# Order of the last encoder store and the first query input's high parts on ScalarE

**Trace summary.** The page is one execution under the profiler, slowest core; times in us unless marked ns, Lnnn a source line. Parts: engine busy times, 40 slices in busy tenths (PEclk is TensorE's granted clock), DMA queues, the critical chain, the costliest instruction groups (busy, mean ns, idle before and its releaser), DMA issues.

```text
span 3037.6 us, 35011 instructions
## 1 busy us (share of the span) xinstructions
PE 2995.1 (99%) x13054; PEld 2279.8 (75%) x13054; DVE 1262.2 (42%) x1717; ACT 1052.6 (35%) x1313; POOL 1044.8 (34%) x526
## 2 busy tenths in 40 slices
PE   9999999999999999999999999999999999999998
PEld 7878888888888888887878888888888744444443
DVE  3140001410014100131048888865233259999962
ACT  2131111331113211133167887853434222222232
POOL 4434444464444444446431211243333511111110
PEclk9999999999999999999999999999999999999999
DMA  4333333253332333325420110134222411111420
GB/s 175 104 97 121 121 111 102 94 175 128 111 100 94 128 120 110 99 98 170 129 83 28 45 38 28 56 93 150 80 86 76 167 35 42 56 52 45 156 76 0
DMA packets 145840, 287.02 MB, mean 94 GB/s; under 512 B 10961, under 2 KB 85969, under 8 KB 144466
## 3 DMA queue, kind: packets, MB, share of 16 engines
q1 hardware_dynamic: 105602, 259.31, 26.5%
q10 hardware_dynamic: 39120, 26.38, 2.7%
q0 software_dynamic: 1024, 0.07, 0.1%
HBM read 240.10 MB, written 45.62 MB: 94 GB/s over the span
## 4 chain that ended last, share of the span: by engine, by line
PE 93%; DVE 5%; issue 1%; ACT 1%; POOL 0%; DMA 0%; ACTq 0%; POOLq 0%
PE ps L315 24%; PE ps L316 24%; PE ps L317 24%; PE ps L1724 14%; PE ps L1664 2%; PE ps L1825 1%; PE ps L1798 1%; DVE hT_hi L1063 1%; DVE hT_lo L1065 1%; PE ps L1837 0%; DVE g_t L1331 0%; DVE u_t L1204 0%; PE ps L1531 0%; PE ps L1785 0%; PE ps L1769 0%
## 5 line engine op out<-in xcount | busy, mean ns | idle before, releaser
L930 POOL TENSOR_TENSOR w_lo<-raw,w_hi 128x1024 fp32r<-128x1024 f32 x272 | 654.3, 2406 | 835.8 <-ACT w_hi L538 723.0
L538 ACT ACTIVATE w_hi<-raw 128x1024 fp32r<-128x1024 f32 x224 | 237.5, 1060 | 929.3 <-PE ps L317 925.1
L315 PE MATMUL ps<-hT_hi,w_lo 128*128 128x512 f32 x1024 | 404.5, 395 | 8.9 <-DVE hT_lo L1065 4.9
L315 PE MATMUL ps<-w_hi,x_lo 128*128 128x512 f32 x1024 | 399.5, 390 | 3.9 <-POOL w_lo L930 3.9
L316 PE MATMUL ps<-w_lo,x_hi 128*128 128x512 f32 x1024 | 399.3, 390 | 0.0
L317 PE MATMUL ps<-w_hi,x_hi 128*128 128x512 f32 x1024 | 399.2, 390 | 0.0
L317 PE MATMUL ps<-hT_hi,w_hi 128*128 128x512 f32 x1024 | 398.7, 389 | 0.0
L316 PE MATMUL ps<-hT_lo,w_hi 128*128 128x512 f32 x1024 | 398.7, 389 | 0.0
L1120 DVE TENSOR_SCALAR stage<-ps,colt 128x512 f32<-128x512 f32 x64 | 48.1, 751 | 607.2 <-PE ps L317 597.2
L1087 DVE TENSOR_TENSOR h<-ps,b1row 128x512 f32<-128x512 f32 x64 | 39.7, 683 | 619.0 <-PE ps L317 619.0
L315 PEld LDWEIGHTS ps<-hT_hi,w_lo 128*128 128x128 f32 x1024 | 192.3, 188 | 54.2 <-DVE hT_lo L1065 12.3
(11 more groups left out here) (183 smaller groups left out, 4896.9 us busy)
## 6 DMA issues: line engine op xcount, KB each, us to landing
raw<-in_w_units SPq DMA_DIRECT2D x272, 512.0 KB, 3.5
raw<-s_T SPq DMA_DIRECT2D x64, 512.0 KB, 4.6
s_T<-stage ACTq DMA_DIRECT2D x64, 256.0 KB, 2.3
at_T<-out_st SPq DMA_DIRECT2D x64, 256.0 KB, 2.3
at_t<-at_T SPq DMA_DIRECT2D x32, 512.0 KB, 3.3
raw<-in_x_units SPq DMA_DIRECT2D x24, 512.0 KB, 4.0
sup_d<-st SPq DMA_DIRECT2D x6, 768.0 KB, 3.7
b1row<-in_b ACTq DMA_DIRECT2D x16, 256.0 KB, 3.6
```

The source lines that it names most:

```text
L315: pe.matmul(out, ll, rh, start=start, stop=False)
L538: act.activation(w_hi[u_slot(u, static)][:, :], raw[static % RAW][:, :], ACT.Identity).then_inc(hi_done, 1)
L930: pool.tensor_tensor(lo, raw[slot][:, :].rearrange("p (k b) -> p k b", k=2) if len(lo.shape) == 3 else raw[slot][:, :], hi.bitcast(F32), A ...
```

**Old kernel.**

| what | value |
|---|---|
| median time of three runs | 3041.03 us |
| time of the profiled execution | 3039.46 us |
| its span, first to last instruction | 3037.6 us |
| TensorE matmul busy | 2995.1 us (99%) |
| VectorE, ScalarE, GpSimd busy | 42%, 35%, 34% |
| TensorE's share of the chain that ended last | 93% |
| mean granted TensorE clock | 0.996 of full speed |
| loads `raw<-s_T`, 512 KB, issue to landing | 4.6 us (median) |

**Computes.**

```python
def enc(W1, b1, g, be, W2, b2):
    h = jax.nn.gelu(_ln(x @ W1.T + b1, g, be), approximate=False)
    return (h @ W2.T + b2).reshape(Bsz, N, D)
sr = enc(er_W1, er_b1, er_g1, er_be1, er_W2, er_b2)
si = enc(ei_W1, ei_b1, ei_g1, ei_be1, ei_W2, ei_b2)
qr = heads(sr @ Wq_r.T + bq_r)
qi = heads(si @ Wq_i.T + bq_i)
kr = heads(sr @ Wk_r.T + bk_r)
ki = heads(si @ Wk_i.T + bk_i)
```

**Patch.** The last store of the second encoder in the second half is taken out of the encoder loop and issued behind `high_s(0, 0)`. The wait for the last use of the weights in front of `high_s(0, 0)` goes. The wait for the last transpose stays.

```diff
--- before.py
+++ after.py
@@ -638,8 +638,6 @@
                                 store_s(og * 4 - 1, og - 1, KD - 1)
                             else:
                                 store_s(og * 4 + q - 1, og, q - 1)
-                    if e == 1 and half == HALVES - 1:
-                        store_s(OC - 1, N - 1, KD - 1)
 
             def high_s(t, slot):
                 for e in range(2):
@@ -681,8 +679,8 @@
                         act.activation(mag[:, :, :], mag[:, :, :], ACT.Exp, scale=HD ** -0.5).then_inc(exp_done, 1)
 
             act.wait_ge(tr_done, 4 * KH)
-            act.wait_ge(w_used, CREDIT_W + 4 * U_PASS)
             high_s(0, 0)
+            store_s(OC - 1, N - 1, KD - 1, 1, HALVES - 1)
             score_tile(0, 0, first=True)
             with act.Fori(0, 3) as i:
                 score_tile(2 * i + 1, 1)
```

**Predicted.** TensorE was taken to set the end, with 93% of the span. The tenth projection matmul was to start 5.4 us earlier, 3.75 us from the stop and about 1.7 us from clock and second wait: 3035.6 us, range 3033.5 to 3038.2.

**Effect.**

| what | before | after |
|---|---|---|
| median of 22 runs each | 3041.40 us | 3035.43 us |
| lowest to highest | 3038.80 to 3043.53 us | 3033.97 to 3039.12 us |
| time of the profiled execution | 3039.46 us | 3038.84 us |
| its span | 3037.6 us | 3036.9 us |
| TensorE's wait ahead of the first projection | 4.7 us | 0.9 us |

The account below looks back on a forecast made before the run.

Parts of the forecast that it names:

- The stop: TensorE's 4.68 us wait between the second encoder and the first query projection; the change takes 3.75 us off it.
- GpSimd's pace: GpSimd makes the low parts at 1.24 us each: eight in 9.92 us from 1528.21, ending near 1538.2.
- The last raw buffer: Input for ScalarE's early reads: freed at 1528.21, its data lands 4.6 us later, near 1532.8, early enough.
- The clock: First projection matmuls: full clock instead of 0.50 until 1543.97, together with a second small wait, gives about 1.7 us.
- Nothing behind competes: Behind the first projections TensorE is busy in all of the following 40 us, so the gain should last.
- The strongest way to the other side: ScalarE's reads stall on a late raw buffer, holding last store and mask; TensorE waits some 6 us: 3042 us; slower 0.04.

**Why the prediction was right, and where its sum was loose.**

The prediction was 3035.6 us for the likeliest case, within 0.2% of before; measured were 3035.43 us, 5.97 us less than before. The main cause is the one it named: before, ScalarE made the high parts (rounded copies) of the first query input only behind the last eviction and its store, so GpSimd's first two low parts (what the rounding left over) were late and TensorE stopped for 4.7 us. After, all high parts are made by 1533.35, ahead of the last eviction at 1535.60, and TensorE's stop is 0.9 us. That the time was met to 0.2 us is in part luck: the prediction took 5.4 us off 3041.03 us, the median of three runs, where the 22 runs have 3041.40 us and the gain was 5.97 us.

**The stop.** The prediction took 3.75 us off it, down to the eviction and a handover of 0.15 us from its end to the first matmul. From the start of the last eviction to the first projection matmul it was 4.65 us and is 0.85 us: 3.80 us. The handover took 0.10 us. Both edits are needed: with only the wait for the weights dropped the kernel took 3040.49 us (ratio 0.9999), with only the store moved 3040.30 us (0.9997), neither to be told from before. With the wait dropped alone the first matmul came 4.63 us behind the start of the eviction, as before; with the store moved alone 3.40 us, as the wait for the weights ends with the last encoder matmul.

**GpSimd's pace.** Eight low parts in 9.92 us from 1528.21 were to end near 1538.2; they took 10.00 us from 1528.22. The prediction took 1.24 us for each from the length of the group of eight, and not the 1.30 us that a single record shows. The Trainium skill, page "Perfetto Trace Analysis", section "GPSIMD Engine Instruction", says to time such instructions by the spacing of their starts and not by the reported duration; the trace agrees, 8 x 1.30 us being 10.4 us where 9.9 to 10.0 us passed.

**The last raw buffer.** It was to land near 1532.8 us; ScalarE went on at 1532.19. There was time for either.

**The clock.** The prediction gave about 1.7 us to "the clock together with a second small wait". The sum is right: the tenth matmul came 5.40 us earlier, 1.60 us beyond the stop. But the two are not two costs to be added, and the prediction did not ask what the clock is worth by itself. With the stop of the kernel before filled by 20 extra matmuls the clock stayed at 1.00, and the tenth matmul came only 0.52 us earlier: GpSimd gave the second pair of low parts 2.4 us behind the first, and TensorE at full clock waited 0.78 us for it. So half clock was mostly hidden behind GpSimd in the kernel before. With the low parts early the clock counts: with one added wait that made TensorE stop for 2.67 us with all data ready, six matmuls ran at half clock and cost 1.3 us over the stop.

**Nothing behind competes.** This held. The 5.4 us are whole at the last interference matmul, 1300 us later, in three traces of the kernel after, and with the stop put back at the boundary its 3.1 us were still missing there.

**The strongest way to the other side** was that ScalarE stalls on a late buffer and holds the last store, and with it the mask, for 3042 us. ScalarE did stall, for 2.59 us, but was done 2.2 us before the eviction began; the store was issued 0.78 us behind the eviction's start, before it was 0.79 us.

**What the prediction did not foresee** is the spread behind the boundary. Its range of 3033.5 to 3038.2 us holds the median, but 5 of the 22 runs lie above it, up to 3039.12 us. In one profiled execution of the kernel after three groups of matmuls in the last 130 us took 30.2 us and in two others 27.8 us, in the one of before 25.6 us; over the group of 32 matmuls among them the granted clock was 0.85, 0.89 in one of the two others, and 1.00 before. That a single pair of spans (3037.6 and 3036.9 us) shows 0.7 us and the medians 6 us is this. The tail, behind the last interference matmul, was 184.5 to 184.7 us in three traces of kernels with the last store ahead of the high parts, and 186.8 to 189.2 us in five of kernels with it behind. The medians show no such loss, as 5.97 us is more than the 5.4 us at the boundary, but the interval of the ratio is 3 to 7 us. Whether the change shifts the tail, and so where the 0.5 us between 5.4 and 5.97 us come from, is open.

The Trainium skill, page "TensorE: Matmul & The Clock Gate", section "What's actually happening", says that the window in which the clock gate looks is free-running, so that the same kernel measures different numbers of cold matmuls from run to run. The traces of the kernel after agree: the same 32 matmuls near its end took 15.68, 15.69 and 16.47 us in three of them, and a group of 16 ahead of them 8.54, 8.56 and 10.11 us. That the 32 took 13.99 us in all three traces of kernels with the store ahead shows that chance between executions need not be all of it.

**What to carry to other kernels.**

An engine's program order can hold work that is ready behind a store's wait; when two waits stand ahead of it, take both away, as here neither alone showed a gain in the median. A stop of TensorE ahead of a chain of producers costs its length and may cost half clock behind it, but first look whether the producer's pace would hide the slow matmuls anyway: here curing the clock alone gave 0.5 us and curing the stop 5.4 us. For gains near 0.2% compare a stretch between two marks in the traces, and the medians of many runs, never two spans.

**What the runs showed of the hardware that was not expected.**

- With a stop of 2.67 us the granted clock was at 0.50 by its end, in one trace; with one of 0.89 us it stayed at 1.00, in three traces.
- The clock may fall late. With a stop of 3.43 us TensorE ran six matmuls at a pace of 0.23 us and only then went to 0.50, just ahead of a second wait of 0.71 us, and the matmuls were at full pace again some 8 us behind the first; with a stop of 4.68 us it fell behind the first matmul, and they were at full pace 3.8 us behind it. So in these two traces the shorter stop lost more: the 40th matmul started 16.16 us behind the eviction's start against 15.25 us.
